# Both diagonal groups of a half of the heads run together, then both state groups

## The chip, the cores and the metric

The kernel runs on one core of a Trainium2 chip. The metric is the device time of one execution in microseconds (us), lower is better. The core has TensorE (PE in the profile, with its weight loads as PEld), the vector engine (DVE), ScalarE (ACT), GpSimd (POOL) and SyncE (SP), which here issues the DMAs. Each engine works through its own queue in order and waits on semaphores for the others.

## What is computed

A token block of 2 x 4096 rows of 512 is normalised, sent through a state-space layer and through a gate, and added back:

```python
xn = _layernorm(x, axis=-1)
s = _L0_attn_ref(xn, ...)          # projection, conv of 4 taps, silu, ssd, gate z, rms norm, W_out
g = _silu(_L0_ffn_ref(xn, ...))    # two mixed projections, squared relu, sigmoid
x = x + s * g
```

The part that the change touches is ssd, per chunk and head:

```python
Y_diag = jnp.einsum('bcln,bcsn,bhcls,bcshp->bclhp', C, B, Lm, x)
states = jnp.einsum('bcln,bhcl,bclhp->bchpn', B, decay_states, x)
...
Y_off = jnp.einsum('bcln,bchpn,bhcl->bclhp', C, states, sdo)
return (Y_diag + Y_off).reshape(b, L, h, p)
```

There are 16 heads of 64, a state of 128 and 1024 inner channels. The kernel uses chunks of 128 tokens in place of the reference's 64, which gives the same sums.

## The kernel before

The kernel has two phases, one after the other. The first (ffn_phase) makes the layer norm, the gate and the rows of decays, and takes some 670 us. The second (ssm_phase) goes over the 8192 tokens in 32 tiles of 256; each tile has two chunks c of 128 tokens. Its order of work is written out by hand for every engine, in one function named body per engine, where the first and the last tile are unrolled and a hardware loop runs the 30 between.

In a tile, PE makes ten projections of 128 channels (project, q = 0 to 9; 24 fp32r matmuls for two), of which ACT starts the convolution (conv_in), DVE adds three taps (conv_tap, L1472), ACT takes tanh (conv_tanh, L1307) and DVE finishes silu (conv_out, L1483). The last projections come late in the tile: conv_out(n, 9) is needed by the last transposes, x_pair(n, 3) (L1725), and by_head on DVE then scales them by the step sizes into xd and xdd. PE also makes the gate z in four groups (z_part, 24 matmuls each).

The heads are taken in two halves h, and with the chunk c they make four units i, in the order (c, h) = (0, 0), (1, 0), (0, 1), (1, 1). For each unit there are three pieces of work on PE:

- diag(n, i) (L1743 to L1754, its matmuls at L1752): 8 products of 64 rows by 128 columns, two instructions each, into the banks of y. They need lm, which DVE masks (mask, lm_done), and xd.
- off(n, i) (L1756 to L1771, its matmuls at L1767): the part of y from the state, in the same form, with ct_grown from POOL (grow_ct, L1192, ct_done) and the state before this chunk: for c = 0 the state of the tile before, for c = 1 the middle state, which add_state on DVE (L1555, state_set) has made from the new state of the first chunk.
- new_state(n, i) (L1737): one fp32 product of 128 by 512, into state_ps; add_state adds it to the decayed state.

What follows on diag and off outside PE: the counter diag_done lets SP load cum_rows for the next tile into the place of lm (load_cum, L1111), from which ACT makes the decays exp(...) (decay, L1319 and L1323); off_done lets SP load grow_rows (load_grow, L1117), which POOL multiplies (grow_ct), and lets POOL decay the states (decay_state, L1210). SP's queue per tile is: store of the output, the columns, x, cum_rows of unit 0, grow_rows of unit 2, cum_rows of unit 1, grow_rows of unit 3, gate and residual, then grow_rows 1, cum_rows 3, decays, cum_rows 2, grow_rows 0 of the next tile.

ACT's queue near the end of a tile is: conv_in(n, 9), conv_tanh(n, 8), decay(n+1, 0), conv_tanh(n, 9), decay(n+1, 1), decay(n+1, 2), round_x(n+1), z_tanh(n, 2), y_high(n, 0), z_tanh(n, 3). DVE's is: mask(n, 2), add_state(n, 0), taps of q = 8 with conv_out(n, 7) among them, taps of q = 9, mask(n, 3), conv_out(n, 8), conv_out(n, 9), by_head 2 and 3, add_state(n, 1), add_y, z_gate(n, 1), add_y, add_y, add_state(n, 2), add_y, z_gate(n, 2). The next tile's project(n+1, 0) writes the bank that z_gate(n, 2) reads and waits for it. In the first tile DVE also has eight split_low (L1460), four of them between conv_out(0, 8) and conv_out(0, 9).

PE's order in the second part of a tile is: project 8 and 9, diag 0, new_state 0, diag 1, off 0, off 1, x_pair 2, z_part 2, new_state 1, x_pair 3, z_part 3, new_state 2, diag 2, off 2, diag 3, off 3, new_state 3.

Of the kernel before, what the change touches and what calls it, by code (L numbers as in the profile page):

```python
# [946 lines left out]
def ssm_phase(nc, u_rows, xh_cols, xl_cols, cum_rows, grow_rows, decs, ahead, w_out, gate_rows, out_rows, ident, tri,  # L947
# [3 lines left out]
    C = 2  # L951
# [9 lines left out]
    QT = XT // 2  # L961
# [3 lines left out]
    with ctx:  # L965
# [6 lines left out]
        def sem(name):  # L972
            return ctx.enter_context(nc.semaphore("s_" + name))
# [57 lines left out]
        S = {**ahead.S, **{n: sem(n) for n in names}}  # L1031
# [23 lines left out]
        def state_in(i):  # L1055
            c, h = CH[i]
            return mid_state if c else state[:, half(h)]
# [225 lines left out]
        def _(act):  # L1283
# [88 lines left out]
            def body(n, first_tile, last_tile):  # L1372
# [52 lines left out]
                    first_step([], range(4))  # L1425
                conv_in(n, 9, first_tile)
                conv_tanh(n, 8, first_tile)
                if not last_tile:
                    decay(n + 1, 0)
                conv_tanh(n, 9, first_tile)  # L1430
                if first_tile:
                    first_step([], range(4, XT))
                if not last_tile:
# [229 lines left out]
        def _(pe):  # L1663
# [76 lines left out]
            def y_block(j, e, c):  # L1740
                return y_pair(j)[e * HEAD:(e + 1) * HEAD, c * P:(c + 1) * P]

            def diag(n, i, first_tile):  # L1743
                c, h = CH[i]
                pe.wait_ge(S["lm_done"], n * 4 + i + 1)
                pe.wait_ge(S["xdd_done"], n * QT + 2 * (h + 1))
                if i == 0 and not first_tile:
                    pe.wait_ge(S["o_mult"], C * n)
                for j in range(4 * h, 4 * h + 4):
                    for e in range(2):  # L1750
                        at = j * P + e * HEAD
                        last = nc.tensor.matmul(y_block(j, e, c), xd[:, c, at:at + HEAD], lm[:, i, 2 * (j - 4 * h) + e, :],  # L1752
                                                start=(c == 0 and j % 2 == 0), stop=False)
                last.then_inc(S["diag_done"], 1)  # L1754

            def off(n, i, first_tile, last_tile=False):  # L1756
                c, h = CH[i]
                pe.wait_ge(S["ct_done"], n * 4 + i + 1)
                if c:
                    pe.wait_ge(S["state_set"], n * 4 + (i - 1 if last_tile else i))  # L1760
                elif not first_tile:
                    pe.wait_ge(S["state_set"], 4 * n - 2 + i)
                before = state_in(i)
                for j in range(4):
                    for e in range(2):
                        at = j * P + e * HEAD
                        last = nc.tensor.matmul(y_block(4 * h + j, e, c), before[:, at:at + HEAD],  # L1767
                                                ct_grown[:, i % 2, 2 * j + e, :], start=False,
                                                stop=(c == 1 and j % 2 == 1))
                    if j % 2:  # L1770
                        last.then_inc(S["off_done"], 1)  # L1771

            def sum_squares(n):
                pe.wait_ge(S["sq_sum"], 4 * (n + 1))
# [20 lines left out]
            def body(n, first_tile, last_tile):  # L1795
                project(n, 0, first_tile)
                project(n, 1, first_tile)
                if not first_tile:
                    output(n - 1, 0)
                project(n, 2, first_tile)  # L1800
                project(n, 3, first_tile)
                z_part(n, 0, first_tile)
                project(n, 4, first_tile)
                if not first_tile:
                    output(n - 1, 1)
                project(n, 5, first_tile)
                x_pair(n, 0, first_tile)
                b_pair(n, first_tile)
                if not first_tile:
                    sum_squares(n - 1)  # L1810
                project(n, 6, first_tile)
                if not first_tile:
                    output(n - 1, 2)
                chunk_products(n)
                x_pair(n, 1, first_tile)
                project(n, 7, first_tile)
                if not first_tile:
                    output(n - 1, 3)
                z_part(n, 1, first_tile)
                project(n, 8, first_tile)  # L1820
                project(n, 9, first_tile)
                diag(n, 0, first_tile)
                new_state(n, 0)
                diag(n, 1, first_tile)
                off(n, 0, first_tile)
                off(n, 1, first_tile)
                x_pair(n, 2, first_tile)
                z_part(n, 2, first_tile)
                if not last_tile:
                    new_state(n, 1)  # L1830
                x_pair(n, 3, first_tile)
                z_part(n, 3, first_tile)
                new_state(n, 2, last_tile)
                diag(n, 2, first_tile)
                off(n, 2, first_tile)
                diag(n, 3, first_tile)
                off(n, 3, first_tile, last_tile)
                if not last_tile:
                    new_state(n, 3)

# [73 lines left out]
```

## Time and profile before

| | |
|---|---|
| median of 3 runs | 2336.54 us (2335.72 to 2337.71) |
| profiled execution | 2339.11 us, span 2337.4 us |
| mean granted TensorE clock | 0.995 of full speed |
| PE busy | 2284.9 us (98%), 16508 instructions |
| DVE busy | 1839.4 us (79%) |
| ACT busy | 1425.4 us (61%) |
| POOL busy | 1142.7 us (49%) |
| DMA | 301.48 MB, mean 129 GB/s |

The times are those of one execution, taken by the hardware profiler; the durations of matmuls are modelled and overlap, so that the work of PE is read from one start to the next start. In a timeline each row is a group of like instructions one after the other: the start in us from the start of the span, how long the group lasted, the engine, the line of the kernel, the operation with its output and inputs, the count, and in brackets the idle time of the engine ahead of it with what ended it. A tile named w_in_raw is the space that lm, xd, xdd, the middle state and others share.

### The profile page before, as it was taken

The numbers are of one execution on the slowest core, as the hardware profiler recorded it, in microseconds if no ns is written. First come the engines' busy times: TensorE is split into PE (matmuls) and PEld (weight loads), VectorE is DVE, ScalarE is ACT, GpSimd is POOL, SyncE is SP. The second block draws the span as 40 slices with busy tenths as digits, with TensorE's granted clock in tenths as the row PEclk, the third lists the DMA queues.
The fourth block names the chain that finished last, engine by engine and source line by source line (L and its number), as shares of the span: only waits on it lengthen the run. The fifth ranks groups of instructions, "written<-read, shape, count | busy, mean of one in ns | idle before, by whom it ended". The sixth has DMA issues, their size and how long they took to land.

```text
span 2337.4 us, 50773 instructions
## 1 busy us (share of the span) xinstructions
PE 2284.9 (98%) x16508; PEld 1958.6 (84%) x16508; DVE 1839.4 (79%) x3391; ACT 1425.4 (61%) x3223; POOL 1142.7 (49%) x927
## 2 busy tenths in 40 slices
PE   6999999999988999999999999999999999999998
PEld 5777777777777888988888888888888888888897
DVE  6887878787878778777777777787777777777876
ACT  4555555555576666666656666666666666666663
POOL 2434343333314555555555555554555555555555
PEclk9999999999999999999999999999999999999999
DMA  6332323232343444333344343334434333444431
GB/s 209 110 116 94 132 94 132 94 132 94 116 138 119 160 141 147 126 118 118 128 154 154 134 139 118 118 118 153 154 131 153 118 118 118 136 157 143 146 128 55
DMA packets 158652, 301.48 MB, mean 129 GB/s; under 512 B 26528, under 2 KB 65440, under 8 KB 158112
## 3 DMA queue, kind: packets, MB, share of 16 engines
q1 hardware_dynamic: 158624, 301.13, 38.3%
q8 instruction: 15, 0.25, 0.0%
q14 instruction: 13, 0.11, 0.0%
HBM read 230.80 MB, written 70.29 MB: 129 GB/s over the span
## 4 chain that ended last, share of the span: by engine, by line
PE 66%; DMA 2%; ACT 1%; DVE 1%; issue 1%; POOL 0%; POOLq 0%; SPq 0%; ACTq 0%; DVEq 0%
PE s_proj L1669 26%; PE s_out L1669 15%; PE s_state_ps L1737 4%; PE s_state_ps L1669 4%; PE s_g_ps L1669 4%; PE s_pair L1725 3%; PE s_pair L1752 3%; PE s_out L1752 2%; PE s_pair L1767 2%; DMA ahead_w_in_raw<-cum_rows 2%; PE s_out L1767 2%; ACT ahead_w_in_raw L1319 1%; PE s_g_ps L1711 1%; PE s_pair L1777 0%; DVE s_wo_lo L1460 0%
## 5 line engine op out<-in xcount | busy, mean ns | idle before, releaser
L1669 PE MATMUL s_proj<-ahead_x_split,ahead_front 128*128 128x260 f32 (+1 forms) x5376 | 717.6, 288 | 4.7 <-PEq L44 3.2
L1669 PEld LDWEIGHTS s_proj<-ahead_x_split,ahead_front 128*128 128x128 f32 x5376 | 672.4, 190 | 26.4 <-issue 18.4
L1472 DVE SCALAR_TENSOR_TENSOR ahead_w_in_raw<-s_proj,ahead_taps,ahead_w_in_raw 128x256 f32<-128x256 f32 x960 | 456.5, 481 | 174.0 <-ACT ahead_w_in_raw L1297 154.6
L1192 POOL TENSOR_TENSOR s_ct_grown<-s_ct_grown,s_ct 128x1024 f32<-128x1024 f32 x128 | 305.9, 2401 | 119.6 <-DMA s_ct_grown<-grow_rows 118.9
L1319 ACT ACTIVATE ahead_w_in_raw<-ahead_w_in_raw,s_cum 128x128 f32<-128x128 f32 x1024 | 325.2, 389 | 52.4 <-DMA ahead_w_in_raw<-cum_rows 51.7
L1297 ACT ACTIVATE ahead_w_in_raw<-s_proj,ahead_tap_bias,ahead_taps 128x256 f32<-128x256 f32 x320 | 180.1, 563 | 279.1 <-DVE s_xs L1483 141.2
L1669 PE MATMUL s_out<-s_wo_hi,s_y_hi 128*128 128x512 f32 x512 | 203.7, 398 | 1.9 <-DVE s_y_lo L1538 1.9
L1669 PE MATMUL s_out<-s_wo_hi,s_y_lo 128*128 128x512 f32 x512 | 203.2, 397 | 0.0
L1669 PE MATMUL s_out<-s_wo_lo,s_y_hi 128*128 128x512 f32 x512 | 202.2, 395 | 0.0
L1218 POOL TENSOR_TENSOR s_gz<-s_xs,s_gz 128x512 f32<-128x512 f32 x128 | 165.1, 1302 | 67.2 <-DVE s_xs L1532 66.9
L791 PE MATMUL f_ps_k<-ahead_front 128*128 128x512 f32 x768 | 182.9, 393 | 6.7 <-DVE ahead_front L599 3.1
L791 PE MATMUL f_ps_r<-ahead_front 128*128 128x512 f32 x768 | 187.1, 397 | 0.7
L1307 ACT ACTIVATE s_xs<-ahead_w_in_raw 128x256 f32<-128x256 f32 x320 | 128.8, 413 | 96.7 <-DVE ahead_w_in_raw L1472 95.8
L791 PEld LDWEIGHTS f_ps_k<-ahead_front 128*128 128x128 f32 x768 | 142.5, 188 | 45.7 <-ACT f_kr L506 11.9
L406 ACT ACTIVATE ahead_front<-ahead_x_raw 128x512 fp32r<-128x512 f32 x128 | 81.0, 633 | 160.5 <-DVE ahead_x_raw L608 160.4
L1210 POOL TENSOR_TENSOR s_state<-ahead_w_in_raw,s_dec 128x512 f32<-128x512 f32 x62 | 65.0, 1049 | 223.6 <-PE s_out L1767 223.6
L791 PEld LDWEIGHTS f_ps_r<-ahead_front 128*128 128x128 f32 x768 | 143.0, 189 | 36.1 <-ACT f_tr L526 6.3
L1526 DVE TENSOR_TENSOR ahead_w_in_raw<-ahead_w_in_raw,s_gm 128x1024 f32<-128x1024 f32 x128 | 170.6, 1332 | 0.0
L1323 ACT ACTIVATE ahead_w_in_raw<-ahead_w_in_raw 128x512 f32<-128x512 f32 x256 | 162.0, 633 | 8.1
L334 POOL TENSOR_TENSOR f_dt<-f_xt 128x512 f32<-128x512 f32 x64 | 78.9, 1263 | 167.3 <-ACT f_xt L398 167.3
L1483 DVE SCALAR_TENSOR_TENSOR s_xs<-s_xs,ahead_w_in_raw 128x256 f32<-128x256 f32 x256 | 116.5, 466 | 33.8 <-ACT s_xs L1307 33.8
L1223 POOL TENSOR_TENSOR ahead_w_in_raw<-ahead_w_in_raw 128x512 f32<-128x512 f32 x64 | 82.9, 1296 | 120.1 <-ACT ahead_w_in_raw L1334 120.1
(188 smaller groups left out, 4553.9 us busy)
## 6 DMA issues: line engine op xcount, KB each, us to landing
ahead_w_in_raw<-cum_rows SPq DMA_DIRECT2D x128, 512.0 KB, 5.3
s_ct_grown<-grow_rows SPq DMA_DIRECT2D x128, 512.0 KB, 6.0
ahead_x_raw<-xh_cols SPq DMA_DIRECT2D x32, 520.0 KB, 4.2
ahead_x_raw<-xl_cols SPq DMA_DIRECT2D x32, 520.0 KB, 5.2
xh_cols<-ahead_front SPq DMA_DIRECT2D x16, 1024.0 KB, 4.4
xl_cols<-ahead_x_split SPq DMA_DIRECT2D x16, 1024.0 KB, 6.8
s_gate<-gate_rows SPq DMA_DIRECT2D x32, 512.0 KB, 7.3
s_residual<-in_L_attn_u SPq DMA_DIRECT2D x32, 512.0 KB, 8.4
```

The costliest lines, as they stand in the source:

```text
L791: last = nc.tensor.matmul(out, a(k), b(k), start=(k == 0 and j == 0), stop=(k == KD - 1 and j == 2))
L1192: nc.gpsimd.tensor_tensor(v, v, ct[:, c * P:(c + 1) * P].unsqueeze(1).to_broadcast([P, HALF, P]), ALU.mult)\
L1218: nc.gpsimd.tensor_tensor(gz[:, u, :], xs[:, 2 * u:2 * u + 2, :].rearrange("p b t -> p (b t)"), gz[:, u, :], ALU.mult).then_inc(S["y_done" ...
L1297: nc.scalar.activation(acc[:, q % 2, :], proj_ps[q % 2][:, HALO:W], ACT.Identity, bias=tap_bias[:, j:j + 1], scale=taps[:, j, N_TAP - 1:N_ ...
L1307: nc.scalar.activation(xs[:, max(q - 2, q % 2), :], acc[:, q % 2, :], ACT.Tanh).then_inc(S["tanh_done"], 1)
L1319: nc.scalar.activation(lm[:, i, g, :], lm[:, i, g, :], ACT.Relu, bias=cum[:, c, at:at + 1], scale=-1.0).then_inc(S["relu_done"], 1)
L1323: nc.scalar.activation(v, v, ACT.Exp, scale=-1.0).then_inc(S["exp_done"], 1)
L1472: nc.vector.scalar_tensor_tensor(acc[:, q % 2, :], proj_ps[q % 2][:, t + 1:t + 1 + T], taps[:, j, t:t + 1], acc[:, q % 2, :], ALU.mult, AL ...
L1483: nc.vector.scalar_tensor_tensor(out, x, 1.0, acc[:, q % 2, :], ALU.add, ALU.mult)\
L1526: nc.vector.tensor_tensor(v, v, gm[:, c:c + 1, :].to_broadcast([P, HALF, P]), ALU.mult)\
L1669: last = nc.tensor.matmul(out, a(k), b(k), start=(k == 0 and j == 0), stop=(k == blocks - 1 and j == 2))
L1752: last = nc.tensor.matmul(y_block(j, e, c), xd[:, c, at:at + HEAD], lm[:, i, 2 * (j - 4 * h) + e, :], start=(c == 0 and j % 2 == 0), stop= ...
```

## The change

On PE, diag and off lose their own waits. A new function, units(n, h), waits for the masks of both units of a half (lm_done) and for xdd, and in the first half for the finished output of the tile before; then come both diag, then the waits for ct_grown and for state_set, then both off. In the second half the wait for the second ct_grown stands between the two off. state_set is now awaited ahead of the first off of a half, with the count that only the second off had waited for. In the first half new_state(n, 0) goes ahead of both diag. On ACT, conv_tanh(n, 9) goes ahead of decay(n+1, 0). The matmuls themselves, the loads, and the orders of DVE, POOL and SP stay as they are.

```diff
--- before.py
+++ after.py
@@ -1425,9 +1425,9 @@
                     first_step([], range(4))
                 conv_in(n, 9, first_tile)
                 conv_tanh(n, 8, first_tile)
+                conv_tanh(n, 9, first_tile)
                 if not last_tile:
                     decay(n + 1, 0)
-                conv_tanh(n, 9, first_tile)
                 if first_tile:
                     first_step([], range(4, XT))
                 if not last_tile:
@@ -1740,12 +1740,8 @@
             def y_block(j, e, c):
                 return y_pair(j)[e * HEAD:(e + 1) * HEAD, c * P:(c + 1) * P]
 
-            def diag(n, i, first_tile):
+            def diag(n, i):
                 c, h = CH[i]
-                pe.wait_ge(S["lm_done"], n * 4 + i + 1)
-                pe.wait_ge(S["xdd_done"], n * QT + 2 * (h + 1))
-                if i == 0 and not first_tile:
-                    pe.wait_ge(S["o_mult"], C * n)
                 for j in range(4 * h, 4 * h + 4):
                     for e in range(2):
                         at = j * P + e * HEAD
@@ -1753,13 +1749,8 @@
                                                 start=(c == 0 and j % 2 == 0), stop=False)
                 last.then_inc(S["diag_done"], 1)
 
-            def off(n, i, first_tile, last_tile=False):
+            def off(n, i):
                 c, h = CH[i]
-                pe.wait_ge(S["ct_done"], n * 4 + i + 1)
-                if c:
-                    pe.wait_ge(S["state_set"], n * 4 + (i - 1 if last_tile else i))
-                elif not first_tile:
-                    pe.wait_ge(S["state_set"], 4 * n - 2 + i)
                 before = state_in(i)
                 for j in range(4):
                     for e in range(2):
@@ -1769,6 +1760,21 @@
                                                 stop=(c == 1 and j % 2 == 1))
                     if j % 2:
                         last.then_inc(S["off_done"], 1)
+
+            def units(n, h, first_tile, last_tile=False):
+                i = 2 * h
+                pe.wait_ge(S["lm_done"], n * 4 + i + 2)
+                pe.wait_ge(S["xdd_done"], n * QT + i + 2)
+                if h == 0 and not first_tile:
+                    pe.wait_ge(S["o_mult"], C * n)
+                diag(n, i)
+                diag(n, i + 1)
+                pe.wait_ge(S["ct_done"], n * 4 + (2 if h == 0 else 3))
+                pe.wait_ge(S["state_set"], n * 4 + (i if last_tile else i + 1))
+                off(n, i)
+                if h == 1:
+                    pe.wait_ge(S["ct_done"], n * 4 + 4)
+                off(n, i + 1)
 
             def sum_squares(n):
                 pe.wait_ge(S["sq_sum"], 4 * (n + 1))
@@ -1819,11 +1825,8 @@
                 z_part(n, 1, first_tile)
                 project(n, 8, first_tile)
                 project(n, 9, first_tile)
-                diag(n, 0, first_tile)
                 new_state(n, 0)
-                diag(n, 1, first_tile)
-                off(n, 0, first_tile)
-                off(n, 1, first_tile)
+                units(n, 0, first_tile)
                 x_pair(n, 2, first_tile)
                 z_part(n, 2, first_tile)
                 if not last_tile:
@@ -1831,10 +1834,7 @@
                 x_pair(n, 3, first_tile)
                 z_part(n, 3, first_tile)
                 new_state(n, 2, last_tile)
-                diag(n, 2, first_tile)
-                off(n, 2, first_tile)
-                diag(n, 3, first_tile)
-                off(n, 3, first_tile, last_tile)
+                units(n, 1, first_tile, last_tile)
                 if not last_tile:
                     new_state(n, 3)
```

## Rows read from the trace of the kernel before

**Rows 1.** Waits on PE: who waited for whom, us in total, times, longest

```profile
PE s_pair L1725 <- DVE s_xs L1483: 8.4, 5, 6.1
```

**Rows 2.** Timeline of PE, first half: start, duration, line, operands, count [idle before]

```profile
1319.33 3.03 PE L1669 MATMUL s_proj<-ahead_x_split,ahead_front 128*128 128x260 f32 x24
1322.29 1.09 PE L1752 MATMUL s_out<-ahead_w_in_raw 128*64 128x128 f32 x16
1323.31 1.12 PE L1737 MATMUL s_state_ps<-ahead_w_in_raw,s_b_tok 128*128 128x512 f32 x2
1324.37 1.09 PE L1752 MATMUL s_out<-ahead_w_in_raw 128*64 128x128 f32 x16
1325.29 1.04 PE L1767 MATMUL s_out<-s_ct_grown,s_state 128*64 128x128 f32 x16
1326.17 1.04 PE L1767 MATMUL s_out<-s_ct_grown,ahead_w_in_raw 128*64 128x128 f32 x16
1327.14 0.66 PE L1725 MATMUL s_pair<-ident,s_xs 128*128 128x128 f32 x4
```

**Rows 3.** Timeline of PE, same tile, from new_state(n, 1) to the next tile

```profile
1330.48 1.02 PE L1737 MATMUL s_state_ps<-ahead_w_in_raw,s_b_tok 128*128 128x512 f32 x2
1331.80 0.66 PE L1725 MATMUL s_pair<-ident,s_xs 128*128 128x128 f32 x4 [0.29 <-DVE s_xs L1483]
1332.21 3.09 PE L1669 MATMUL s_proj<-ahead_x_split,ahead_front 128*128 128x256 f32 x24
1335.14 1.02 PE L1737 MATMUL s_state_ps<-ahead_w_in_raw,s_b_tok 128*128 128x512 f32 x2
1336.09 1.09 PE L1752 MATMUL s_pair<-ahead_w_in_raw 128*64 128x128 f32 x16
1337.01 1.04 PE L1767 MATMUL s_pair<-s_ct_grown,s_state 128*64 128x128 f32 x16
...
1340.29 3.44 PE L1669 MATMUL s_proj<-ahead_x_split,ahead_front 128*128 128x260 f32 x24
```

**Rows 4.** Timeline of PE, new_state(n, 1) and the next z group, third and 31st tile

```profile
816.62 1.02 PE L1737 MATMUL s_state_ps<-ahead_w_in_raw,s_b_tok 128*128 128x512 f32 x2
...
817.83 2.37 PE L1669 MATMUL s_proj<-ahead_x_split,ahead_front 128*128 128x256 f32 x18
...
2256.56 1.02 PE L1737 MATMUL s_state_ps<-ahead_w_in_raw,s_b_tok 128*128 128x512 f32 x2
...
2257.96 0.36 PE L1669 MATMUL s_proj<-ahead_x_split,ahead_front 128*128 128x256 f32 x1
```

**Rows 5.** Timeline of ACT, same tile as rows 2, around conv_tanh(n, 9)

```profile
1329.03 1.28 ACT L1319 ACTIVATE ahead_w_in_raw<-ahead_w_in_raw,s_cum 128x128 f32<-128x128 f32 x4 [1.77 <-DMA ahead_w_in_raw<-cum_rows]
...
1330.88 0.40 ACT L1307 ACTIVATE s_xs<-ahead_w_in_raw 128x256 f32<-128x256 f32 x1
```

**Rows 6.** Timeline of DVE, same tile: add_state, taps, conv_out(n, 9), add_state, z_gate

```profile
1324.48 0.69 DVE L1555 TENSOR_TENSOR ahead_w_in_raw<-ahead_w_in_raw,s_state_ps 128x512 f32<-128x512 f32 x1 [2.22 <-PE s_state_ps L1737]
...
1325.81 2.43 DVE L1472 SCALAR_TENSOR_TENSOR ahead_w_in_raw<-s_proj,ahead_taps,ahead_w_in_raw 128x256 f32<-128x256 f32 x5
...
1331.32 0.43 DVE L1483 SCALAR_TENSOR_TENSOR s_xs<-s_xs,ahead_w_in_raw 128x256 f32<-128x256 f32 x1 [1.22 <-ACT s_xs L1307]
...
1336.42 0.68 DVE L1555 TENSOR_TENSOR ahead_w_in_raw<-ahead_w_in_raw,s_state_ps 128x512 f32<-128x512 f32 x1
...
1338.07 0.69 DVE L1508 SCALAR_TENSOR_TENSOR s_gz<-s_gz,s_proj 128x512 f32<-128x512 f32 x1 [0.57 <-ACT s_gz L1330]
```

**Rows 7.** Timeline of POOL, same tile: grow_ct(n, 3)

```profile
1335.15 2.38 POOL L1192 TENSOR_TENSOR s_ct_grown<-s_ct_grown,s_ct 128x1024 f32<-128x1024 f32 x1 [0.60 <-DMA s_ct_grown<-grow_rows]
```

**Rows 8.** Timeline of SP, same tile: load of cum_rows, next tile's unit 0

```profile
1323.58 0.35 SPq L1111 DMA_DIRECT2D ahead_w_in_raw<-cum_rows  x1
```

**Rows 9.** Timeline of DVE, first tile: four split_low

```profile
704.98 6.92 DVE L1460 SCALAR_TENSOR_TENSOR s_wo_lo<-ahead_x_raw,ahead_norm_cols,s_wo_hi 128x512 fp32r<-128x512 f32 x4
```

**Rows 10.** Page, DMA issues: load of the gate, count, size, us to landing

```profile
s_gate<-gate_rows SPq DMA_DIRECT2D x32, 512.0 KB, 7.3
```

## The prediction, made before the run

> **What bounds the kernel now.** I read the page first: TensorE (PE) is busy for 98% of the span, the vector engine (DVE) for 79%, ScalarE (ACT) for 61%, POOL for 49%. So the end is set by the PE's queue, and only two things can be gained: time between PE instructions, and waits in its queue. The second view is who waited for whom on PE [rows 1]: in the recurrent part one line matters, the transposes of x_pair (L1725) waiting for conv_out on DVE (L1483). Third, the timeline of PE in one steady tile. I chose the thirteenth of the 32 (anchored at 1311 us), because of the 30 loop tiles it has the longest stall, so margins read there are the narrow ones. A steady tile lasts 51.4 us ((2256.56 - 816.62) / 28 tiles [rows 4]). I read it by the distance from one group's start to the next group's start, since the durations of matmul groups overlap. From tile to tile every such distance repeats to 0.01 or 0.02 us, except one: from new_state(n, 1) to the z group behind x_pair(n, 3). It is 1.73 us here [rows 3], 1.21 us where nothing waits and 1.40 us in the last loop tile [rows 4]; over the 29 pairs from the one to the other the mean is 1.41 us. The cause is on ACT [rows 5]: conv_tanh(n, 9) (L1307, started 1330.88) stands behind decay(n+1, 0), which itself stood idle 1.77 us for the load of cum_rows until 1329.03; DVE then stood idle 1.22 us before conv_out(n, 9) for that tanh [rows 6], and x_pair(n, 3) needs conv_out(n, 9).
>
> The idle column of the waits view would put a smaller price on this: 8.4 us in all, of which 6.1 is the first tile [rows 1]. The Trainium skill, "Perfetto Trace Analysis", section "Per-instruction lifecycle" (Tensor Engine Instruction), says that a matmul's end is computed from its size and not observed. By the idle column the stall would be worth at most 2.3 us; the starts are worth 6.0 us (below), and I go by them.
>
> **Part 1: the order in the first half of a tile.** Before [rows 2]: 24 projection matmuls from 1319.33, diag(n, 0) 1322.29, new_state(n, 0) 1323.31, diag(n, 1) 1324.37, off(n, 0) 1325.29, off(n, 1) 1326.17, x_pair 1327.14: distances 2.96, 1.02, 1.06, 0.92, 0.88, 0.97, together 7.81 us. A 64-wide group behind another costs 0.88; going from diag to the full-width new_state costs 1.02, and a new_state that comes behind a 64-wide group takes 1.06 until the next diag, while new_state(n, 2), which comes behind a full-width group, takes 0.95 (1335.14 to 1336.09) [rows 3]. After: projections, new_state, diag, diag, off, off, x_pair. The second half shows new_state to diag 0.95 and the first group behind it 0.92 [rows 3]; then 0.88, 0.88 and 0.97 [rows 2]. Only "projection, then new_state" is in no row. The nearest is z group to new_state, 2.93 us (1332.21 to 1335.14) [rows 3], with 256 columns per matmul instead of 260; 24 x 4 columns at the granted 2.4 GHz add 0.04, so 2.97 (bounds 2.93 and 3.03). Sum after 7.57: **0.24 us gained per tile** (0.18 to 0.28). In the first tile it is lost again: there x_pair(0, 3) waits some 6 us for conv_out behind four split_low on DVE, 6.92 us [rows 9], which the change does not move. Left are 31 tiles: 31 x 0.24 = 7.4 us.
>
> **The waits of part 1.** new_state(n, 0) needs xdd, b_tok and the z gate, both diag need the masks of units 0 and 1. All of these come from DVE's queue in front of add_state(n, 0), or are waited for there, and that queue was empty 2.22 us before 1324.48 [rows 6], at 1322.26, when projections still ran on PE. They cost nothing. The new wait is off(n, 0) for add_state(n, 0) (only off(n, 1) had it); behind it in PE's queue stand both off groups, x_pair and all the rest, and decay_state on POOL and the loads of grow_rows wait for the off groups. add_state began 1.17 us after its new_state (1323.31 to 1324.48) and lasts 0.69. After: new_state at 1322.30, add_state 1323.47 to 1324.16, off(n, 0) due at 1325.05: margin 0.9, cost 0. Without that cover each 0.1 us late costs 3 us in the whole run. ct_grown of unit 1 has been ready for long. Its gain stands beside it: DVE's queue behind add_state (taps of q = 8 and 9, L1472) moves ahead by 1.0 us.
>
> **Part 2: conv_tanh(n, 9) ahead of decay(n+1, 0).** The taps that it needs ended at 1328.24 [rows 6], after the change at 1327.2, so tanh runs by 1327.8 and ACT gives up only idle time. DVE was free for conv_out(n, 9) at 1330.1 (1331.32 less 1.22) [rows 6], after the change at 1329.1; done by 1329.5. x_pair(n, 3) follows new_state(n, 1), which is due at 1330.48 - 0.24 and takes about 0.85. Margin 1.6 us, so the distance of 1.41 falls to 1.21 in 30 loop tiles: 30 x 0.20 = **6.0 us** (0 if something else holds x_pair; 6.0 is all there is).
>
> **What pays.** diag(n, 0) ends 0.96 us later, and SP's load of cum_rows for the next tile's unit 0 waits for it: issued at 1323.58 [rows 8], now 1324.54. It is ahead of SP's first load of grow_rows, which waits for off(n, 0) and comes 0.24 earlier, so nothing on SP is held up; the load of cum_rows of unit 1 stands behind that one and comes 0.24 earlier too. ACT saw that load 5.45 us after issue; after the change at 1329.99. tanh (0.40 [rows 5], of which the next instruction overlaps some; I count 0.3) is no longer between the two decays, so ACT's later work (decay(n+1, 2), round_x, z_tanh(n, 2)) shifts by at most +0.65 us, or by less where it waits for another load anyway; I take +0.45, nearer the upper end, because the decays run back to back. z_gate(n, 2) on DVE, ended 1338.76 [rows 6], then ends 1339.21 (bounds 1338.8 and 1339.4). project(n+1, 0) needs it, and starts at 1340.29 - 0.24 - 0.52 = 1339.53 [rows 3]: margin 0.3 us, the narrowest of all.
>
> **Part 3: the second half.** new_state(n, 2) stays in front; diag, off, diag, off becomes diag, diag, off, off, all 64 wide, at 0.92 and 0.88 each: 0 us. Fewer wait instructions are worth nothing visible: off to off with a wait is 0.88 [rows 2]. off(n, 2) gains the wait for add_state(n, 2), which before only off(n, 3) had; behind it in PE's queue stand off(n, 3), new_state(n, 3) and the next tile. It would be 1334.38 + 1.17 + 0.68 = 1336.23; off(n, 2) is due at 1337.13. Margin 0.9. DVE's queue in front of add_state(n, 2) ended at 1336.42 [rows 6] and comes about 0.7 earlier with x_pair. off(n, 3) is due at 1338.01 and needs grow_ct(n, 3) on POOL, done 1337.53 [rows 7], 0.2 earlier after the change, because its load follows off(n, 1). Margin 0.5 to 0.7. diag(n, 3) ends earlier and off(n, 2) later; the loads that they release stand on SP behind the one that waits for off(n, 3), so nothing starts later; decay_state(n, 3) on POOL waits for off(n, 2), but stands behind grow_ct(n, 3) and two gates there.
>
> **Sum.** 7.4 + 6.0 = 13.4 us. The profiled execution lasted 2339.11 us (span 2337.4 and 1.7 around it), 2.6 above the median 2336.54; it would become 2325.7. Against the median: 2336.5 - 13.4 = **2323 us**, -0.57%. Bounds of part 1 (0.18 to 0.28) put it between 2322 and 2325.
>
> **Rivals.** (a) Only the order pays: something else holds x_pair(n, 3), for instance DVE reaching conv_out(n, 9) late. For it: conv_out(n, 9) stands behind mask(n, 3) and conv_out(n, 8) in DVE's queue, whatever ACT does. Against: 1.6 us of margin. 2336.5 - 7.4 = 2329. (b) Only the stall goes: the bubbles at new_state are its own and not those of the change of width. Against: 0.95 and 1.06 for the same instruction. The Trainium skill, "TensorEngine Tiling (Array Packing)", section "Key Properties", says that a change of tiling mode drains the engine; by that this rival falls. 2336.5 - 6.0 = 2330.5. (c) A wait takes the stall's place: off for add_state or for grow_ct, or project(n+1, 0) for z_gate, and takes back about 0.44 us per tile; the margins of 0.3 to 0.9 speak against it. 2336. (d) **Slower**: the delayed load of cum_rows now lands among the grow_rows loads and takes longer. A load of the same size in that bunch, s_gate, takes 7.3 us [rows 10]. Then ACT starts 1.85 us later still, z_gate(n, 2) ends at 1341.06, project(n+1, 0) starts 0.8 us later than before: 30 x 0.8 = 24, 2360 us. It eats from 5.8 us after issue and decides from 6.5. Against: it is still the first of the bunch, since the next load waits for off(n, 0).
>
> **How the numbers follow.** Forecast 0.66, (a) 0.09, (b) 0.07, (c) 0.10, (d) 0.08. A measurement of this kernel can tell about 0.2%, 4.7 us, from no change: faster means under 2331.9. Forecast, (a) and (b) are faster: 0.82; (c) is same: 0.10; (d) slower: 0.08. The range leaves out (c) and (d), and takes in (a), (b) and a little more than the upper bound of part 1: 2320 to 2332.
>
> **What would show it.** Right: diag, diag, off, off at 0.92, 0.88, 0.88, 0.97; new_state(n, 0) to diag 0.95; new_state(n, 1) to the z group 1.21 in every loop tile; a steady tile of 51.0 us; conv_tanh before the relus on ACT. Wrong: a start-to-start distance above 0.95 ahead of off(n, 0), off(n, 2) or off(n, 3), or a longer one ahead of project(n+1, 0), with DVE idle for z_tanh(n, 2) longer than now.

## The result, and the profile after

| | before | after |
|---|---|---|
| median of 4 runs each, same chip | 2336.39 us (2335.72 to 2337.71) | 2321.71 us (2319.30 to 2322.92) |
| ratio, with its 95% interval | | 0.9929 [0.9916, 0.9942] |
| profiled execution, span | 2339.11 us, 2337.4 us | 2322.92 us, 2321.2 us |
| 30 steady tiles, from one tile's start to the next | 1542.67 us, 51.42 each | 1525.80 us, 50.86 each |

The kernel became 0.71% faster by the ratio; the two medians differ by 14.7 us, a ratio of 0.9937, which lies inside the interval. The ratio on the 2336.5 us of the forecast is 2319.9 us (2316.9 to 2322.9); the forecast was 2323, with a range from 2320, so the gain was larger than the range allowed, by little. A tile's start is here the start of its first group on PE, the matmuls at L1711 (in the thirteenth tile 1311.38 before and 1306.10 after); times "after the anchor" count from there. The spans differ by 16.2 us and the 30 steady tiles by 16.9. The first tile gives nothing (59.95 and 60.01 us), nor does what lies from the last tile's start to the end of PE's last matmul (43.0 and 43.1); what precedes the first tile's start is 0.4 longer (686.25 and 686.63). So the whole gain lies in the steady tiles, 0.56 us in each.

The page after, busy time by engine:

```profile
PE 2268.8 (98%) x16508; PEld 1958.8 (84%) x16508; DVE 1858.2 (80%) x3391; ACT 1426.4 (61%) x3223; POOL 1170.0 (50%) x927
```

PE's busy time fell by 16.1 us with the same 16508 instructions, and PE is still the bound. DVE and POOL got busier by 19 and 27 us, though they do the same work; the last section comes back to that.

The timeline of PE after, the thirteenth tile, from z_part(n, 1) to the second half's state groups (start, duration, line, operands, count; it answers to [rows 2, 3]):

```profile
1311.22 2.99 PE L1669 MATMUL s_g_ps<-ahead_x_split,ahead_front 128*128 128x256 f32 x24
1314.05 3.03 PE L1669 MATMUL s_proj<-ahead_x_split,ahead_front 128*128 128x260 f32 x24
1316.92 1.02 PE L1737 MATMUL s_state_ps<-ahead_w_in_raw,s_b_tok 128*128 128x512 f32 x2
1317.87 1.97 PE L1748 MATMUL s_out<-ahead_w_in_raw 128*64 128x128 f32 x32
1319.66 1.04 PE L1758 MATMUL s_out<-s_ct_grown,s_state 128*64 128x128 f32 x16
1320.54 1.04 PE L1758 MATMUL s_out<-s_ct_grown,ahead_w_in_raw 128*64 128x128 f32 x16
1321.51 0.66 PE L1725 MATMUL s_pair<-ident,s_xs 128*128 128x128 f32 x4
1321.92 3.08 PE L1669 MATMUL s_proj<-ahead_x_split,ahead_front 128*128 128x256 f32 x24
1324.85 1.02 PE L1737 MATMUL s_state_ps<-ahead_w_in_raw,s_b_tok 128*128 128x512 f32 x2
1325.70 0.60 PE L1725 MATMUL s_pair<-ident,s_xs 128*128 128x128 f32 x4
1326.06 3.08 PE L1669 MATMUL s_proj<-ahead_x_split,ahead_front 128*128 128x256 f32 x24
1328.97 1.02 PE L1737 MATMUL s_state_ps<-ahead_w_in_raw,s_b_tok 128*128 128x512 f32 x2
1329.92 1.97 PE L1748 MATMUL s_pair<-ahead_w_in_raw 128*64 128x128 f32 x32
1331.72 1.04 PE L1758 MATMUL s_pair<-s_ct_grown,s_state 128*64 128x128 f32 x16
1332.59 1.04 PE L1758 MATMUL s_pair<-s_ct_grown,ahead_w_in_raw 128*64 128x128 f32 x16
```

Read it by starts. First half, from the start of the last projections to x_pair: projections to new_state 2.87, new_state to diag 0.95, both diag 1.79, off to off 0.88, off to x_pair 0.97: 7.46 us, where [rows 2] make 7.81. That is **0.35 us per tile, not 0.24**, and all of the difference is in the first distance, 2.87 instead of the 2.97 assumed. Then new_state(n, 1) to the z group: 1324.85 to 1326.06 is 1.21 (0.85 and 0.36), with no idle time in brackets on x_pair; the 30 loop tiles lie within 0.01 of that, where before the mean was 1.41. That is the 0.20 of the forecast. In the second half 0.95, 1.80, 0.87: as before in sum. 0.35 and 0.20 are the 0.56 that a tile got shorter, to rounding.

The timeline of ACT after, same tile (in brackets the idle time ahead and what ended it), which answers to [rows 5]:

```profile
1321.77 0.42 ACT L1307 ACTIVATE s_xs<-ahead_w_in_raw 128x256 f32<-128x256 f32 x1 [1.01 <-DVE ahead_w_in_raw L1472]
1323.34 1.28 ACT L1319 ACTIVATE ahead_w_in_raw<-ahead_w_in_raw,s_cum 128x128 f32<-128x128 f32 x4 [1.16 <-DMA ahead_w_in_raw<-cum_rows]
```

conv_tanh(n, 9) now runs 15.67 us after the anchor (19.50 before, in this tile), in time in which ACT waits anyway. The load that ACT waits for next had been issued at

```profile
1319.16 0.35 SPq L1111 DMA_DIRECT2D ahead_w_in_raw<-cum_rows  x1
```

by SP's timeline: 13.06 us after the anchor, 0.86 later than in [rows 8] (12.20). Yet ACT starts its decay 17.24 after the anchor here (17.65 before), and in the mean of the steady tiles 17.29 after and 17.33 before. The landings themselves have means of 17.21 and 17.24. The load was issued later and did not land later.

DVE and POOL after, same tile:

```profile
1317.97 0.69 DVE L1555 TENSOR_TENSOR ahead_w_in_raw<-ahead_w_in_raw,s_state_ps 128x512 f32<-128x512 f32 x1 [1.00 <-PE s_state_ps L1737]
...
1321.65 1.35 DVE L1526 TENSOR_TENSOR ahead_w_in_raw<-ahead_w_in_raw,s_gm 128x1024 f32<-128x1024 f32 x1
1322.93 1.60 DVE L1483 SCALAR_TENSOR_TENSOR s_xs<-s_xs,ahead_w_in_raw 128x256 f32<-128x256 f32 x2
...
1326.34 0.69 DVE L1501 TENSOR_TENSOR ahead_w_in_raw<-s_pair,s_dec 128x512 f32<-128x512 f32 x1 [0.62 <-PE s_pair L1725]
...
1331.97 0.69 DVE L1508 SCALAR_TENSOR_TENSOR s_gz<-s_gz,s_proj 128x512 f32<-128x512 f32 x1 [0.86 <-ACT s_gz L1330]
```

```profile
1322.00 1.91 POOL L1210 TENSOR_TENSOR ahead_w_in_raw<-s_state,s_dec 128x512 f32<-128x512 f32 x1
1326.17 2.41 POOL L1192 TENSOR_TENSOR s_ct_grown<-s_ct_grown,s_ct 128x1024 f32<-128x1024 f32 x1 [2.27 <-DMA s_ct_grown<-grow_rows]
```

add_state(n, 0) ends at 1318.66, 1.0 us ahead of off(n, 0): the new wait costs nothing. conv_out of q = 8 and 9 ends at 1324.53, 1.17 us ahead of x_pair(n, 3) at 1325.70: that cover is 0.4 thinner than the 1.6 reckoned, because the two took 1.60 us together beside POOL's decay_state(n, 1) (L1210).

### The profile page after: what moved, and what is told of

Read it like the earlier page. It is cut to its first block, busy times and chain, and to the rows that moved or that the text cites. A ratio compares the mean times of both kernels' runs of the same rounds, so it can differ in the third digit from the quotient of the medians.

```text
span 2321.2 us, 50677 instructions
## 1 busy us (share of the span) xinstructions
PE 2268.8 (98%) x16508; PEld 1958.8 (84%) x16508; DVE 1858.2 (80%) x3391; ACT 1426.4 (61%) x3223; POOL 1170.0 (50%) x927
## 4 chain that ended last, share of the span: by engine, by line
PE 69%; DVE 1%; ACT 1%; issue 0%; POOL 0%; POOLq 0%; ACTq 0%; DVEq 0%
PE s_proj L1669 27%; PE s_out L1669 15%; PE s_state_ps L1737 5%; PE s_state_ps L1669 4%; PE s_g_ps L1669 4%; PE s_pair L1725 3%; PE s_pair L1748 3%; PE s_out L1748 3%; PE s_out L1758 2%; PE s_pair L1758 2%; PE s_g_ps L1711 1%; PE s_pair L1783 0%; ACT ahead_w_in_raw L1319 0%; PE s_g_ps L1704 0%; DVE ahead_w_in_raw L1472 0%
## 5 line engine op out<-in xcount | busy, mean ns | idle before, releaser
L1192 POOL TENSOR_TENSOR s_ct_grown<-s_ct_grown,s_ct 128x1024 f32<-128x1024 f32 x128 | 305.8, 2400 | 88.0 <-DMA s_ct_grown<-grow_rows 84.3
L1210 POOL TENSOR_TENSOR s_state<-ahead_w_in_raw,s_dec 128x512 f32<-128x512 f32 x62 | 64.8, 1045 | 213.5 <-PE s_out L1758 213.5
L1526 DVE TENSOR_TENSOR ahead_w_in_raw<-ahead_w_in_raw,s_gm 128x1024 f32<-128x1024 f32 x128 | 162.9, 1273 | 0.0
L1483 DVE SCALAR_TENSOR_TENSOR s_xs<-s_xs,ahead_w_in_raw 128x256 f32<-128x256 f32 x256 | 142.3, 575 | 6.8 <-ACT s_xs L1307 6.8
```

The source lines that it names most:

```text
L1192: nc.gpsimd.tensor_tensor(v, v, ct[:, c * P:(c + 1) * P].unsqueeze(1).to_broadcast([P, HALF, P]), ALU.mult)\
L1483: nc.vector.scalar_tensor_tensor(out, x, 1.0, acc[:, q % 2, :], ALU.add, ALU.mult)\
L1526: nc.vector.tensor_tensor(v, v, gm[:, c:c + 1, :].to_broadcast([P, HALF, P]), ALU.mult)\
```

## The experiments

Each was timed against the kernel before on the same chip. The kernel before had a median of 2338.41 us beside the ACT move alone, the order alone and the two halves, of 2341.31 beside the version in which POOL is held, and of 2339.41 beside the other four, so they are compared by ratio, and tile by tile in the traces.

**The ACT move alone.**

```diff
 conv_tanh(n, 8, first_tile)
+conv_tanh(n, 9, first_tile)
 if not last_tile:
     decay(n + 1, 0)
-conv_tanh(n, 9, first_tile)
```

> The kernel before with the ACT move alone: conv_tanh(n, 9) ahead of decay(n+1, 0). Theory (two terms that add): the stall ahead of x_pair(n, 3) goes, new_state(n, 1) to the next z group 1.21 us in every loop tile instead of a mean of 1.41, and nothing else changes: 2336.4 - 6.0 = 2330.4 us. Rival (the stall comes from DVE's queue, not from ACT's order): the distance stays near 1.41 and the time at 2336.4.

Measured: 2331.11 us, ratio 0.9967 [0.9954, 0.998]; the 30 steady tiles are 6.07 us shorter. PE around new_state(n, 1), thirteenth tile:

```profile
1328.18 1.02 PE L1737 MATMUL s_state_ps<-ahead_w_in_raw,s_b_tok 128*128 128x512 f32 x2
1329.04 0.60 PE L1725 MATMUL s_pair<-ident,s_xs 128*128 128x128 f32 x4
1329.39 3.08 PE L1669 MATMUL s_proj<-ahead_x_split,ahead_front 128*128 128x256 f32 x24
```

1.21 us to the z group, in every loop tile. Part 2 is worth its 6.0 us by itself. The price from starts holds, and not the 2.3 that the idle column would give. The rule that the prediction cites from the Trainium skill, "Perfetto Trace Analysis", section "Per-instruction lifecycle" (a matmul's end is computed), fits this: idle times that start from such ends showed 2.3 of the 6.07 us.

**The order alone**: the changed kernel with that same edit taken back.

> The changed kernel with the ACT move undone: decay(n+1, 0) again ahead of conv_tanh(n, 9). Theory: the order on PE still saves 0.35 us in a tile (10.9 us in all), but diag(n, 0) ends later, so the load of cum_rows is issued later by some 0.9 us, the tanh behind that decay comes later by as much, and x_pair(n, 3) waits about 1.5 us in each loop tile: 2321.7 + 30 x 1.5, about 2365 us, slower than before. Rival (the load lands when the transfers ahead of it are through, whenever it is issued): the wait is about 0.5 us and the time about 2337 us. Second rival (the two terms are independent): 2321.7 + 6.0 = 2327.7 us.

Measured: 2358.45 us (2352.33 to 2369.56), ratio 1.0079 [1.006, 1.0097]. It is *slower* than the kernel before, by 0.8%, though both halves of the PE order are in it. The time is near the 2365 expected, but not in the way expected: the load of cum_rows did not come later (in the mean it lands 17.22 us after the anchor, 17.24 before), so that the number came near is luck. The trace is of the slowest of the six executions, 2369.56 us; its 30 steady tiles are 32.9 us longer than before. The waits view of PE names one place (us in total, times, longest; [rows 1] has 8.4):

```profile
PE s_pair L1725 <- DVE s_xs L1483: 42.2, 30, 6.2
```

The distance from new_state(n, 1) to x_pair(n, 3), 0.86 at its shortest, falls into two kinds. In 17 of the 30 loop tiles it is 1.06 to 1.48; in 13 it is 2.70 to 4.23. The first kind is the old stall, grown by what the order saved: conv_tanh(n, 9), held behind the load of cum_rows, starts 19.08 us after the anchor in these tiles (19.18 in the mean before), while new_state(n, 1) has moved from 19.10 to 18.74. PE comes 0.36 earlier, the tanh only 0.10, and the distance has grown by 0.25 in the mean (1.00 to 1.25). The second kind shows on DVE and POOL. In the ninth tile of this kernel, PE, DVE and POOL:

```profile
1135.85 1.02 PE L1737 MATMUL s_state_ps<-ahead_w_in_raw,s_b_tok 128*128 128x512 f32 x2
1139.22 1.09 PE L1725 MATMUL s_pair<-ident,s_xs 128*128 128x128 f32 x4 [2.36 <-DVE s_xs L1483]
1139.96 4.30 PE L1669 MATMUL s_proj<-ahead_x_split,ahead_front 128*128 128x256 f32 x24
1144.11 1.02 PE L1737 MATMUL s_state_ps<-ahead_w_in_raw,s_b_tok 128*128 128x512 f32 x2
```

```profile
1136.61 2.56 DVE L1483 SCALAR_TENSOR_TENSOR s_xs<-s_xs,ahead_w_in_raw 128x256 f32<-128x256 f32 x1 [1.42 <-ACT s_xs L1307]
```

```profile
1136.54 2.35 POOL L1192 TENSOR_TENSOR s_ct_grown<-s_ct_grown,s_ct 128x1024 f32<-128x1024 f32 x1 [1.63 <-DMA s_ct_grown<-grow_rows]
```

and in a tile of the first kind, the fifth, DVE and POOL:

```profile
925.97 0.43 DVE L1483 SCALAR_TENSOR_TENSOR s_xs<-s_xs,ahead_w_in_raw 128x256 f32<-128x256 f32 x1 [1.43 <-ACT s_xs L1307]
```

```profile
926.18 2.47 POOL L1192 TENSOR_TENSOR s_ct_grown<-s_ct_grown,s_ct 128x1024 f32<-128x1024 f32 x1 [1.92 <-DMA s_ct_grown<-grow_rows]
```

The same conv_out takes 0.43 us where it starts 0.21 before grow_ct(n, 2), and 2.56 where it starts 0.07 behind it. All 30 tiles follow this: in the 13 long ones conv_out(n, 9) starts 0.02 to 1.05 us behind grow_ct and ends 0.28 behind its end; in the other 17 it starts first or level with it and takes 0.42 or 0.43. In the kernel before, grow_ct(n, 2) started behind conv_out(n, 9) in the tile shown (by 0.82 us, 1332.14 against the 1331.32 of [rows 6]). Its load waits for off(n, 0), which the order brings forward: in the mean it lands 19.65 us after the anchor, 20.23 before. A last cost stands on top: in six of the 13 long tiles the z group behind the stall takes 3.9 to 4.5 us instead of 2.92. The windows view of the ninth tile behind the stall (length, busy time of PE, PEld, DVE, ACT and POOL with counts, granted clock, DMA share, GB/s):

```profile
1139.20:1143.90 4.70, 4.67 (x27) 4.68 (x28) 4.70 (x9) 1.01 (x3) 2.59 (x2) 0.64 0.45 174
```

PE stood idle for 2.36 us, and then the granted clock of the next 4.7 us is 0.64 of full speed, a mixture of the 1.2 and the 2.4 GHz level. In the other seven long tiles the z group took 2.91 to 2.93 us as ever at a granted clock of 1.00, in the third tile behind an idle time of 2.37 and in the second behind 3.22, while in the tenth 1.97 came before a slow group; what decides between them was not tried.

**The order alone, with grow_ct(n, 2) on POOL held until conv_out(n, 9) is done**, to tell whether those two are what collides (two lines are added, so lines behind L1190 are shifted by 2).

```diff
 if i == 0:
     pool.wait_ge(S["conv_done"], n * NT + 2)
+elif i == 2:
+    pool.wait_ge(S["conv_done"], n * NT + NT)
```

> The kernel of pe_only (the changed kernel with the ACT move undone) with one wait more: POOL begins grow_ct(n, 2) only when conv_out(n, 9) on DVE is done. In pe_only x_pair(n, 3) stood about 0.4 us beyond its floor of 0.86 in some 16 tiles and 2.1 to 3.4 us beyond it in 14, and in those conv_out(n, 9) lasted 2.6 us in place of 0.4 and ended with a grow_ct that had begun just ahead of it. Theory (the two, both with all operands in SBUF, exclude each other): the long stalls go, every loop tile has new_state(n, 1) to x_pair(n, 3) at 1.1 to 1.4 us, no z group behind it lasts over 3 us, and the time is about 14 us above the changed kernel, near 2333 us. Rival (the long stalls come from late loads of cum_rows): some 14 tiles keep gaps above 2.7 us and the time stays near 2358 us.

Measured: 2337.24 us, ratio 0.9983 [0.9974, 0.9993]. PE and DVE, ninth tile:

```profile
1127.56 1.02 PE L1739 MATMUL s_state_ps<-ahead_w_in_raw,s_b_tok 128*128 128x512 f32 x2
1128.74 0.66 PE L1727 MATMUL s_pair<-ident,s_xs 128*128 128x128 f32 x4 [0.17 <-DVE s_xs L1485]
```

```profile
1128.26 0.43 DVE L1485 SCALAR_TENSOR_TENSOR s_xs<-s_xs,ahead_w_in_raw 128x256 f32<-128x256 f32 x1 [1.36 <-ACT s_xs L1309]
```

conv_out(n, 9) takes 0.42 or 0.43 us in every loop tile, no z group is longer than 2.93, and 28 of the 30 distances are of the first kind (1.05 to 1.55; the other two are 1.78 and 2.67, where the load of cum_rows landed late: ACT starts its decay at 17.75 and 18.62). So the collision made the long stalls. A wait *added* on POOL took 1.0% off the time (0.9983 against 1.0079). What is left is in the main the first kind: the mean distance to x_pair(n, 3) is 1.35 us, 0.34 more than before, and the 30 tiles last 1542.38 us, as before (16.6 more than the change's, where 14 were expected). Without the ACT move, then, the order is worth nothing: nearly all of the 0.36 us that it saves in a tile is waited for at x_pair(n, 3).

**The first half alone, and the second half alone.** In the one the second half of the changed kernel runs diag, off, diag, off again, with the ACT move kept; its edit is shown. In the other only the second half is changed, and ACT is as before.

```diff
-units(n, 1, first_tile, last_tile)
+diag_alone(n, 2)
+off_alone(n, 2, last_tile)
+diag_alone(n, 3)
+off_alone(n, 3, last_tile)
```

> The changed kernel with the second half as before: diag 2, off 2, diag 3, off 3 with a wait ahead of each. Theory: all of the gain is in the first half and the ACT move: 2321.7 us, within 1.5. Rival (fewer waits and four groups without one save time in the second half too): slower than the changed kernel by 0.1 us a tile or more, 2325 us or above.

> The kernel before with the second half alone changed: diag 2, diag 3, off 2, off 3 with the joint waits; first half and ACT as before. Theory: the same four groups at 0.92, 0.88, 0.88 and 0.97 us, off(n, 2) finds its state ready; 2336.4 us, within 1.5. Rival (joint waits pay): 2333 us or less. Second rival (off(n, 2) now waits for add_state(n, 2), whose place in DVE's queue is not earlier here): 0.1 to 0.3 us a tile, 2339 to 2346 us.

Measured: first half 2318.45 us, ratio 0.9912 [0.9898, 0.9926], with 30 tiles of 1525.80 us, to the hundredth those of the change. Second half 2340.55 us, ratio 1.0006 [0.9996, 1.0017], 1542.55 against 1542.67. The second half is worth 0, as priced.

**The changed kernel once more**, beside three variants of it:

> The changed kernel once more, beside the three kernels after it on the same chip. Theory: what it gains lies in the steady tiles, 0.56 us in each of 30, and 0.3 in the last, so 17 us below the kernel before as measured beside it: a ratio of 0.9928. Rival (part of the first result was the state of that chip, since there the forecast gain was 13.4): a ratio of 0.9943.

Measured: 2318.95 us, ratio 0.9910 [0.9896, 0.9924]; the 30 tiles again 1525.80. The tiles repeat exactly, and what differs between the two comparisons lies outside of them. Both the 13.4 us of the forecast (0.9943) and the 16.9 of the trace (0.9928) lie above this interval, the second just above its end.

**Where the 0.10 us of the mis-sized distance is.** z_part(n, 1) moved behind the projections, so that new_state(n, 0) follows a z group that does not itself stand behind x_pair.

```diff
-z_part(n, 1, first_tile)
 project(n, 8, first_tile)
 project(n, 9, first_tile)
+z_part(n, 1, first_tile)
 new_state(n, 0)
```

> The changed kernel with z_part(n, 1) behind project(n, 9) in place of ahead of project(n, 8), so that new_state(n, 0) comes right behind a z group that itself stands behind projections and not behind transposes. Theory (the extra 0.10 us of a z group that ends in new_state sits at its head, behind the fp32 transposes of x_pair, and going on to new_state costs nothing): z group to new_state 2.83 us. Rival (going from fp32r to the fp32 new_state costs 0.10, as the prediction took it): 2.93 us. The time says little here: project(n, 9) now meets the taps of q = 7 about 0.5 us too early in each tile, so some 15 us more than the changed kernel.

Measured: 2340.45 us, ratio 1.0009 [0.9998, 1.002]. PE, thirteenth tile:

```profile
1322.17 2.99 PE L1669 MATMUL s_g_ps<-ahead_x_split,ahead_front 128*128 128x256 f32 x24
1325.00 1.02 PE L1737 MATMUL s_state_ps<-ahead_w_in_raw,s_b_tok 128*128 128x512 f32 x2
...
1330.01 3.09 PE L1669 MATMUL s_proj<-ahead_x_split,ahead_front 128*128 128x256 f32 x24
1332.93 1.02 PE L1737 MATMUL s_state_ps<-ahead_w_in_raw,s_b_tok 128*128 128x512 f32 x2
```

The same 24 matmuls and the same new_state behind them: 2.83 us where the z group stands behind projections, 2.92 where it stands behind x_pair, in every tile. The extra 0.09 to 0.10 belongs to the *head* of the group, to what it follows. Narrow windows on the two heads show the last matmul ahead, and the group without its first matmul:

```profile
1322.05 0.28 PE L1669 MATMUL s_proj<-ahead_x_split,ahead_front 128*128 128x260 f32 x1
1322.29 2.87 PE L1669 MATMUL s_g_ps<-ahead_x_split,ahead_front 128*128 128x256 f32 x23
1329.98 0.27 PE L1725 MATMUL s_pair<-ident,s_xs 128*128 128x128 f32 x1
1330.21 2.88 PE L1669 MATMUL s_proj<-ahead_x_split,ahead_front 128*128 128x256 f32 x23
```

From the last matmul ahead to the second of the group it is 0.24 us behind the projection and 0.23 behind the transpose. What differs is where the first of the group starts in between: 0.12 behind the projection, but 0.03 behind the transpose. So the 0.09 is not time that the transposes add. The distance from x_pair to the z group is shorter by what the distance from the z group to new_state is longer.

(The version is no gain: without the z group between them projection 9 waits for DVE, 0.30 us in this tile, and the 30 tiles are 17.7 us longer than the change's; about 15 were expected.)

**The new wait, with its cover taken away**: add_state(n, 0) on DVE behind the taps of q = 9.

```diff
-add_state(n, 0)
 conv_tap(n, 8, 0)
 ...
 conv_tap(n, 9, 2)
+add_state(n, 0)
```

> The changed kernel with add_state(n, 0) on DVE moved behind the taps of q = 9, so that the new wait ahead of off(n, 0) is met late. It tests the margin of 0.9 us that the prediction gave that wait. Theory: the taps fill the 1 us in which DVE stood idle, add_state starts at about 13.7 us after the tile's anchor instead of 11.9 and ends 14.4, off(n, 0) starts at about 14.5 instead of 13.56: 0.95 us in each of 31 tiles, 29 us more than the changed kernel. Rival (the wait has more cover than the starts show): no change against the changed kernel.

Measured: 2360.22 us, ratio 1.0085 [1.007, 1.0101]. PE and DVE, thirteenth tile:

```profile
1332.68 1.02 PE L1737 MATMUL s_state_ps<-ahead_w_in_raw,s_b_tok 128*128 128x512 f32 x2
1333.63 1.97 PE L1748 MATMUL s_out<-ahead_w_in_raw 128*64 128x128 f32 x32
1336.55 1.09 PE L1758 MATMUL s_out<-s_ct_grown,s_state 128*64 128x128 f32 x16 [0.96 <-DVE ahead_w_in_raw L1555]
```

```profile
1335.73 0.68 DVE L1555 TENSOR_TENSOR ahead_w_in_raw<-ahead_w_in_raw,s_state_ps 128x512 f32<-128x512 f32 x1
```

add_state now ends 3.73 us behind its new_state's start instead of 1.74, so 1.99 later, and off(n, 0) comes 2.92 behind the diag pair's start instead of 1.79, 1.13 later. The cover was 1.99 - 1.13 = 0.86 us: the 0.9 of the prediction. The wait is real, and it costs nothing only as long as add_state stands first in DVE's queue. The 30 tiles are 35.3 us longer than the change's and the first tile 3.4, more than the 29 us expected, since off(n, 0) came 1.13 us later in a tile and not 0.95.

**Something faster**: x_pair(n, 2) moved beside x_pair(n, 3), to save one change between groups.

```diff
-x_pair(n, 2, first_tile)
 z_part(n, 2, first_tile)
 if not last_tile:
     new_state(n, 1)
+x_pair(n, 2, first_tile)
 x_pair(n, 3, first_tile)
```

> The changed kernel with x_pair(n, 2) moved behind z_part(n, 2) and new_state(n, 1), beside x_pair(n, 3). An attempt at a faster version. Theory (each entry of the transposes from a 64-wide group costs 0.05 us, the head of a z group behind fp32 work 0.10 in either order): 0.05 us a tile, 1 to 2 us below the changed kernel. Rival: DVE gets both by_head at once, so that new_state(n, 2) waits for add_state(n, 1), 0.1 to 0.4 us a tile, 3 to 12 us above it.

Measured: 2328.26 us, ratio 0.9948 [0.9934, 0.9962], 9 us above the change. PE, steady tile:

```profile
1323.17 1.04 PE L1758 MATMUL s_out<-s_ct_grown,ahead_w_in_raw 128*64 128x128 f32 x16
...
1328.73 3.07 PE L1669 MATMUL s_proj<-ahead_x_split,ahead_front 128*128 128x256 f32 x24
1331.80 1.10 PE L1737 MATMUL s_state_ps<-ahead_w_in_raw,s_b_tok 128*128 128x512 f32 x2
1332.83 1.42 PE L1748 MATMUL s_pair<-ahead_w_in_raw 128*64 128x128 f32 x22
```

Nothing is saved between the groups: from off(n, 1) to the z group behind both pairs it is 5.56 us, where the change has 5.52. And the z group to new_state(n, 2) is 3.07 instead of 2.91, and from there to diag 1.03 instead of 0.95: DVE now reaches the work on both pairs later, and add_state(n, 1) behind it ends at 1331.66, which holds new_state(n, 2). No version here beats the changed kernel.

## Why the prediction was right, and where it was wrong

- **What bounds the kernel, and the one stall**: right. PE stayed the bound, and the distance read as the stall is now 1.21 in all loop tiles.
- **Part 1, "Only 'projection, then new_state' is in no row. The nearest is z group to new_state, 2.93 us ... so 2.97 (bounds 2.93 and 3.03)"**: this is the step that failed. It measured 2.87, below the lower bound, so a tile gained 0.35 us and not 0.24 (0.18 to 0.28). The row pairs new_state with a like group of 24 matmuls, but its 2.93 held 0.10 us that come from what stands ahead of the z group: its start is marked 0.03 us behind the last transpose of x_pair, and 0.12 behind a projection, so the distance from x_pair to it is shorter by as much. The sum took the long distance without the short one that goes with it. The variant with the z group behind the projections shows 2.83 from z group to new_state, and 2.83 with the 0.04 for the wider columns is the 2.87. The trace of before had the sign of it: the z group behind x_pair lasts 3.09 us [rows 3], and z_part(n, 1), behind the output products, 2.99, in both traces (the first row of the PE timeline after). The rest of part 1 (0.95, 0.92 and 0.88, 0.88, 0.97) came out as read.
- **Part 1, the first tile gives its gain back**: right (59.95 and 60.01 us). But the last tile was counted as the 31st, and in this trace it gives its 0.35 back too: there off(31, 3) stands idle for 0.47 us until POOL has done grow_ct(31, 3) (`PE s_pair L1758 <- POOL s_ct_grown L1192: 0.5, 1, 0.5` in the waits view of PE); in the trace of the change run once more it is 0.06.
- **The waits of part 1**: right. Cost 0, cover 0.9 forecast and 0.86 found by taking it away.
- **Part 2, 6.0 us**: right, alone (6.07) and in the sum. Its cover was 1.17 us and not 1.6, as conv_out(n, 8) took 1.26 us beside POOL's decay_state(n, 1), and 0.41 before.
- **What pays, "at 1329.99 ... I take +0.45 ... z_gate(n, 2) then ends 1339.21"**: wrong, without effect on the time. The load was issued later as said (0.86 for 0.96), but its landing did not follow its issue. ACT's chain came earlier with the tanh out of it, and z_gate(n, 2) ends 26.58 us after the anchor in the mean of the tiles (26.56 in the rows above: 1332.66 less 1306.10), where it was 27.17. The row used [rows 5] shows a wait for the load; it does not show that the load's issue sets when that wait ends.
- **Part 3, 0 us**: right, by both halves alone.
- **The sum**: 7.4 + 6.0 = 13.4 was treated as two gains side by side. The trace has 16.9 us, 30 x 0.35 = 10.5 and 30 x 0.20 = 6.0 and some rounding. But the two are not independent: the ACT move alone is worth its 6.0, and the 10.5 of the order come only with it. That the sum holds for both together rests on the move that frees x_pair(n, 3) being one of the two.
- **The rivals**: (a), that only the order pays (2329), does not exist as a gain: with the stall left in place the 30 tiles last as long as before when the collision is removed (1542.38 us), and with the collision the kernel is 0.8% slower. (b) falls with the 0.95 for new_state to diag. On this point the Trainium skill's "TensorEngine Tiling (Array Packing)", section "Key Properties" (a change of tiling mode drains the engine), agrees with the trace: 1.06 into a 64-wide group from a new_state that follows one, 0.95 where only one change of width is left. (c) falls because no new stall appears in the loop tiles. What happens without the ACT move, the old stall grown and a collision of DVE and POOL, was among no rival. (d) falls because the load lands no later.

## What to carry to other kernels

A distance from start to start is one piece of a chain. Where a group's start is marked early, the distance behind it is long and the one ahead of it short, so a distance taken from another place must have the same group ahead of it too, or both must be taken together. Before work on the bounding engine is pulled forward, find the next thing that it will wait for and ask whether that is fixed to a load's landing: what is saved ahead of such a point is saved only if that wait goes too. And an earlier queue moves the engines it releases: check which of their long instructions will then run beside a short one on the path.

## What the runs showed of the hardware

- **DVE and POOL hold each other off.** A conv_out on DVE of 0.43 us took 2.56 when grow_ct on POOL (2.35) had started 0.07 us before it, and 0.43 when it started first. With the two kept apart by a wait it took 0.42 or 0.43 in every tile. In the profile the held instruction counts as busy, not as waiting. DVE's L1501, one of whose inputs is in PSUM, is not stretched beside the same grow_ct (0.69 at 1326.34 after). The Trainium skill, "SBUF — State Buffer", section "Who interferes with whom", states this as a rule: a DVE instruction with two SBUF inputs contends with a GpSimd instruction that reads SBUF, and the order of issue decides who blocks; the trace agrees in both orders. The same is in the changed kernel off the path: POOL's decay_state(n, 1) lasts 1.91 us beside mask on DVE (1.05 before), and conv_out(n, 8) behind that mask takes 1.26 (0.41 before). This is why both engines got busier with the same work: in the whole run POOL's L1210 took 26.5 us more and DVE's L1483 25 us more, while the masks (L1526) took 7.7 less.
- **A load issued 0.86 us later landed at the same time.** ACT saw it 17.29 us after the anchor in the mean (17.33 before). SP had issued two loads of x some 2.5 us ahead of it (L1091 and L1092). In the mean the second of them lands 15.9 us after the anchor in both kernels, and cum_rows 1.3 us behind it in both; that the loads of x set its landing fits this, but was not tried.
- **The granted clock fell to 0.64 behind an idle time of 2.36 us** in one group of 24 matmuls, and the group took 4.15 us instead of 2.92; behind 2.37 us, in the third tile of the same execution, it did not fall, nor behind 3.22 us in the second.
